# Reordering the first stage of a fused adaLN, block-sparse FFN and mixture-of-experts kernel: token group 0 ahead of token group 1

## The edit

On ScalarE, VectorE and TensorE the calls ahead of the FFN are put in another order. Group 0's `prep_scale`, `normed`, `normed_low` and `top_blocks` now stand ahead of group 1's steps of the same time. Three `l0_up` of group 0 instead of two stand ahead of the loop, and two of them ahead of `prep_var(1)`. `prep_router(1)` with ScalarE's `normed(1)` moves into the loop, and so do four splits: `x_low(2)`, `cond_w_low(2)` and `split_lo(0, 0, 1)` on VectorE, `split_hi(0, 0, 3)` on ScalarE. `top_blocks(1)` moves from behind `hidden(0)` to behind `hidden(2)`. GpSimd's order (`split_lo` of quarter 3, then `normed_low(1)`) stays, and no work is added or removed.

```diff
--- before.py
+++ after.py
@@ -435,17 +435,15 @@
             neck(1)
             mask_part(2)
             deviation(0)
+            split_hi(0, 0, 0)
+            normed(0)
+            split_hi(0, 0, 2)
             x_high(2)
             cond_w_high(2)
-            split_hi(0, 0, 0)
-            normed(0)
             squares(1)
-            split_hi(0, 0, 2)
+            split_hi(0, 0, 1)
             deviation(1)
             blocks_off(0)
-            split_hi(0, 0, 1)
-            normed(1)
-            split_hi(0, 0, 3)
 
             def prepare(g, t):
                 if t == 0:
@@ -469,6 +467,9 @@
                     hidden(t, u, l0_ready, l0_hi)
                     if u == 2 and g:
                         x1_high(g - 1)
+                    if t == 0:
+                        normed(1)
+                        split_hi(0, 0, 3)
                     if t == 3:
                         blocks_off(1)
                         act.activation(ident_r[:, :], ident, ACT.Copy).then_inc(ident_done, 1)
@@ -716,19 +717,16 @@
             centred(0)
             neck_low(1)
             inverse(0)
-            x_low(2)
+            normed(0)
             conditioned(1)
-            normed(0)
+            normed_low(0)
+            split_lo(0, 0, 0)
             centred(1)
-            split_lo(0, 0, 0)
-            normed_low(0)
             dve.wait_ge(root_set, 2)
+            top_blocks(0)
             inverse(1)
-            top_blocks(0)
-            cond_w_low(2)
             split_lo(0, 0, 2)
             normed(1)
-            split_lo(0, 0, 1)
 
             def prepare(g, t):
                 if t == 0:
@@ -765,6 +763,11 @@
                     if u == 2 and g:
                         x1_low(g - 1)
                     if t == 0:
+                        x_low(2)
+                    if t == 1:
+                        cond_w_low(2)
+                        split_lo(0, 0, 1)
+                    if t == 2:
                         top_blocks(1)
                     if t == 5:
                         x_low(3)
@@ -1254,12 +1257,11 @@
             prep_z(1)
             keep_busy(3)
             prep_var(0)
+            prep_scale(0)
             prep_y(1)
-            prep_scale(0)
-            prep_mean(1)
             pe.wait_ge(vec_in, 16)
             prep_router(0)
-            prep_var(1)
+            prep_mean(1)
 
             def l0_up(g, u):
                 if u == 0:
@@ -1289,18 +1291,21 @@
 
 
             l0_up(0, 0)
+            l0_up(0, 1)
+            prep_var(1)
             prep_off(0)
             prep_scale(1)
-            l0_up(0, 1)
-            prep_router(1)
+            l0_up(0, 2)
             pe.wait_ge(block_w_done, 1)
             for g in range(GROUPS):
                 pe.wait_ge(block_x_done, g + 1)
                 for u in range(FC):
                     h = 2 * (g * FC + u)
-                    if g or u >= 2:
+                    if g or u >= 3:
                         l0_up(g, u)
                     l0_mask(g, u)
+                    if h == 4:
+                        prep_router(1)
                     if h == 6:
                         prep_off(1)
                     prepare(2, h - 2 * PREPARED_FROM[2])
```

## The computation

```python
# layer 0, conditioning: one of 8 profiles per batch
z = relu(x @ down_w[id] + down_b[id])                  # 256 -> 128
y = x + z @ up_w[id] + up_b[id]                        # 128 -> 256
xn = (y - mean(y)) * rsqrt(var(y) + 1e-5) * ln_g[id] + ln_b[id]
# layer 0, FFN: each token keeps 4 of 16 blocks of 64 hidden units
idx = top_k(softmax(xn @ router_w.T + router_b), 4)
h = relu(where(block in idx, xn @ w1.T + b1, 0))       # 256 -> 1024
x = x + h @ w2.T + b2                                  # 1024 -> 256
# layer 1: three shared and two typed experts, a gate, then 2 of 8 experts per token
x = x + moe(gated_experts(x))
```

## Baseline

| | |
|---|---|
| device time, median of 3 | 967.81 us |
| profiled execution, own time | 966.21 us |
| its span in the trace | 964.4 us |
| mean granted TensorE clock | 0.971 |
| TensorE busy | 913.5 us (95%) |
| VectorE busy | 534.6 us (55%) |
| ScalarE busy | 490.0 us (51%) |
| GpSimd busy | 234.5 us (24%) |
| chain that ended last, share of TensorE | 90% |

### Profiler output for the unedited kernel

How to read it: one execution, slowest core, us unless ns; L and a number is a source line. 1 busy time by engine, 2 the same in 40 slices (tenths; PEclk the granted TensorE clock), 3 DMA queues, 4 the chain that set the end, 5 groups by cost and what they waited for, 6 DMA issues and landing times.

```text
span 964.4 us, 16076 instructions
## 1 busy us (share of the span) xinstructions
PE 913.5 (95%) x6037; PEld 829.5 (86%) x6037; DVE 534.6 (55%) x929; ACT 490.0 (51%) x797; POOL 234.5 (24%) x135
## 2 busy tenths in 40 slices
PE   6999998999999999999999999982999999999995
PEld 3778776888888888889999999981899999999995
DVE  4754446322232234225467667655677777777772
ACT  4533234322242223225455555532788888888882
POOL 2010003030010000001112333323144444444443
PEclk9799999899999999999999999995899999999998
DMA  7210003979223002004455655404788888888873
GB/s 252 63 54 1 1 1 125 267 177 268 63 88 130 0 1 88 0 0 137 151 165 182 197 176 183 135 34 158 230 231 234 235 229 233 232 230 230 232 177 33
DMA packets 55552, 135.60 MB, mean 141 GB/s; under 512 B 8680, under 2 KB 25832, under 8 KB 55502
## 3 DMA queue, kind: packets, MB, share of 16 engines
q1 hardware_dynamic: 43150, 107.48, 36.6%
q0 software_dynamic: 12352, 27.43, 12.8%
HBM read 105.10 MB, written 29.79 MB: 140 GB/s over the span
## 4 chain that ended last, share of the span: by engine, by line
PE 90%; DVE 4%; DMA 2%; ACT 2%; issue 1%; POOL 0%; POOLq 0%; SPq 0%; DVEq 0%; ACTq 0%
PE bank L1145 28%; PE bank L1147 27%; PE bank L1146 27%; PE bank L1509 1%; PE bank L1446 1%; PE bank L1184 1%; DMA routed_x<-rows,small 1%; PE bank L1274 1%; PE bank L1355 1%; DMA big<-routed_x 1%; PE bank L1192 1%; PE bank L1212 1%; PE bank L1427 1%; DVE big L862 0%; DMA big<-in_xT 0%
## 5 line engine op out<-in xcount | busy, mean ns | idle before, releaser
L1145 PE MATMUL bank<-act_hi,w_hi 128*128 128x256 f32 (+2 forms) x912 | 293.6, 322 | 3.2 <-DVE act_lo L983 1.4
L1147 PE MATMUL bank<-act_hi,w_lo 128*128 128x256 f32 (+2 forms) x912 | 287.2, 315 | 0.0
L1146 PE MATMUL bank<-act_lo,w_hi 128*128 128x256 f32 (+2 forms) x912 | 287.1, 315 | 0.0
L624 DVE SCALAR_TENSOR_TENSOR h_lo<-bank,h_hi 128x512 fp32r<-128x512 f32 x192 | 132.3, 691 | 275.5 <-ACT h_hi L368 275.4
L368 ACT ACTIVATE h_hi<-bank 128x512 fp32r<-128x512 f32 x192 | 114.5, 598 | 328.4 <-PE bank L1147 267.4
L1145 PEld LDWEIGHTS bank<-act_hi,w_hi 128*128 128x128 f32 x912 | 175.3, 192 | 15.9 <-DVE act_lo L983 1.8
L1146 PEld LDWEIGHTS bank<-act_lo,w_hi 128*128 128x128 f32 x912 | 175.6, 193 | 10.1
L1147 PEld LDWEIGHTS bank<-act_hi,w_lo 128*128 128x128 f32 x912 | 175.2, 192 | 10.5
L1145 PE MATMUL bank<-h_hi,w_hi 128*128 128x512 f32 (+1 forms) x512 | 179.3, 350 | 2.7 <-DVE h_lo L624 2.7
L1146 PE MATMUL bank<-h_lo,w_hi 128*128 128x512 f32 (+1 forms) x512 | 172.9, 338 | 0.0
L1147 PE MATMUL bank<-h_hi,w_lo 128*128 128x512 f32 (+1 forms) x512 | 172.8, 337 | 0.0
(11 more groups left out here) (161 smaller groups left out, 946.9 us busy)
## 6 DMA issues: line engine op xcount, KB each, us to landing
raw<-in_w_moe SPq DMA_DIRECT2D x92, 512.0 KB, 4.8
raw<-in_w_ex SPq DMA_DIRECT2D x64, 512.0 KB, 4.0
routed_x<-rows POOLq DMA_DIRECT2D x2, 8385.0 KB, 43.3
raw<-in_w_sh SPq DMA_DIRECT2D x12, 512.0 KB, 4.1
big<-routed_x SPq DMA_DIRECT2D x23, 258.0 KB, 3.9
big<-in_moe_b SPq DMA_DIRECT2D x23, 128.0 KB, 5.4
big<-in_cond_w SPq DMA_DIRECT2D x8, 260.0 KB, 4.0
big<-in_xT SPq DMA_DIRECT2D x4, 512.0 KB, 5.0
```

Source lines behind the costliest of these rows:

```text
L624: dve.scalar_tensor_tensor(h_lo[:, u % RING, :], bank[u % RING][:, :], 0.0, h_hi[:, u % RING, :].bitcast(F32), ALU.max, ALU.subtract).then ...
L1145: pe.matmul(out, a_hi, b_hi, start=start, stop=False, skip_group_check=True)
L1146: pe.matmul(out, a_hi, b_lo, start=False, stop=False, skip_group_check=True)
L1147: return pe.matmul(out, a_lo, b_hi, start=False, stop=stop, skip_group_check=True)
```

## On the chip

Run time went up by 0.65%.

The changed kernel takes 973.8 us, the median of 5 runs (972.44 to 977.19), against 967.97 us (966.89 to 969.48) for the kernel before, measured beside it. The ratio is 1.0065, with a 95% interval of 1.005 to 1.0079: slower by 0.65%, 5.8 us. The profiled execution took 972.44 us, and its span is 970.6 us instead of 964.4.

What follows compares the result with a forecast made beforehand. The prediction took the chain through all engines up to prep_off(1) as the bound, TensorE being continuously busy from there on. Terms of 1.0 + 1.4 + 1.0 = 3.4 us gave 971.2 us, range 967.4 to 974.5.

Steps and rivals of the forecast that it cites:

- The first mask: First FFN mask near 41.7 us instead of 46.34, l0_up(0, 0) starting near 33.4 instead of 36.44: 4.6 us gained.
- The series behind the mask: ScalarE and VectorE work from first mask to prep_off(1), near 11.5 us with hand-overs; prep_off(1) near 53.2 us, 1.0 later.
- The collision with GpSimd: GpSimd's two subtractions fall on VectorE's two splits ahead of top_blocks(1): 1.4 us added.
- The clock: TensorE idles some 5 us ahead of prep_off(1); 1 us added, an estimate, for the lower granted clock around such gaps.
- The sum: prep_off(1) 1.0 us later by the series, 1.4 for the collision, 1.0 for the clock: 3.4 us slower, 971.2 us.
- The way to faster: Mask at 40 us without the low clock, hidden(1) and splits unhindered, prep_off(1) near 49 us: 964.6 us; faster 0.10.

Runs made afterwards that it cites:

- VectorE's late part alone: Kernel before, with cond_w_low(2) and split_lo(0, 0, 1) moved behind hidden(1) and top_blocks(1) behind hidden(2), old front kept: 975.14 us, ratio 1.0072.

## Afterwards

### Why the prediction was right, and where its sizes were off

**The main cause.** The changed kernel took 973.8 us against 967.97 us, ratio 1.0065 (1.005 to 1.0079), because group 1's block choice, `top_blocks(1)`, was put in VectorE's queue behind two weight splits and the `hidden` of one more FFN step. Its inputs were ready at 47.9 us and it began at 54.22 us; TensorE waited 4.19 us for it and ran at half clock (0.50 in 56 to 60 us) behind the wait. With `top_blocks(1)` alone moved ahead of these splits, and the rest of the change kept, the kernel took 966.98 us, ratio 1.0001 (0.999 to 1.0011). With only the splits and `top_blocks(1)` moved in the kernel before, it took 975.14 us, ratio 1.0072 (1.0055 to 1.0089). The one is enough to take the loss away, the other to make it.

**The direction and the mechanism were right.** The prediction was 971.2 us, slower, in 967.4 to 974.5. It said that the time at which `prep_off(1)` starts passes to the end, with the same FFN work ahead of it in both orders; that the first mask comes 4.6 us earlier, which is the gain; and that a longer series on ScalarE and VectorE behind this mask takes more than that back. In the trace the first mask went from 46.34 to 42.75 us, 3.6 us earlier, and `prep_off(1)` from 52.20 to 57.24 us.

**The first mask** was put at 41.7 us and came at 42.75. Of this 1.05 us, 0.78 is the start of the FFN, at 34.18 us for 33.4: the four matmuls of `prep_mean(1)` ahead of it took 3.60 us, in a stretch at a clock of 0.68 (30 to 35 us), where in the kernel before they took 1.98.

**The series behind the mask** was put at 11.5 us without GpSimd. It took 14.49 us (42.75 to 57.24); less the 3.43 us of the next point that is 11.06. Adding up durations row by row held here within half a us.

**The collision with GpSimd was the term most mis-sized: 1.4 us forecast, 3.43 us measured** (2.47 + 3.40 − 2 × 1.22). The prediction had read that one comparison on VectorE, 1.61 us for 0.43, ended just behind GpSimd's subtraction, and added little more than that one stretch of 1.18 us for both splits. With two of each queued the engines took turns: VectorE's first split waited for GpSimd's first subtraction (ended 49.29 us; split 50.38), GpSimd's second waited for that split (3.37 us instead of 2.39), and VectorE's second split waited for that (ended 52.61 us; split 53.70). Each split ended 1.09 us behind a subtraction. That they took turns is read from these ends. The Trainium skill, "SBUF — State Buffer", section "Who interferes with whom", states that a VectorE instruction with two inputs in SBUF and a GpSimd instruction that reads SBUF contend, and that the one that comes second is blocked for the whole of the first. The trace agrees: 3.40 us for a split of 1.22, and 0.69 us, unstretched, for a `hidden` (at 47.30 us), whose first input is in PSUM, while GpSimd was at work. With GpSimd's two subtractions held back until `top_blocks(1)` was done, the splits took 1.21 and 1.22 us and the kernel 970.56 us, ratio 1.0031 (1.002 to 1.0042): about half of the loss.

**The clock was forecast at 1 us and cost 2.4 us in the stretch behind the wait.** After 4.19 us without work TensorE ran at 0.50, 1.2 GHz, and needed 7.02 us from `prep_off(1)` to the fifth mask instead of 4.63. With 18 matmuls on zeros in the wait it needed 4.62. The Trainium skill, "TensorE: Matmul & The Clock Gate", section "What's actually happening", tells of these two levels and of idleness as what throttles the clock; the rows behind this wait agree. How much of the 2.4 us reaches the end stays open. The kernel with these matmuls in the wait took 972.91 us, ratio 1.0053 (1.0036 to 1.0069), which can't be told from the changed kernel; in its one profiled execution the clock fell twice more (0.57 in 94 to 98 us, 0.66 in 134 to 139 us), where that of the changed kernel stayed at 1.00. The kernel with GpSimd held back points to most of it: its `prep_off(1)` was 1.06 us later than before, its fifth mask 3.34 us, and its time 3.2 us longer (970.56 for 967.37).

**The sum.** At `prep_off(1)` the forecast was 2.4 us (1.0 + 1.4), the trace shows 5.04; with the clock 3.4 and 7.43. The errors did not cancel: the first mask, the collision and the clock each came out worse than forecast, and only the series was 0.44 us shorter. The medians differ by 5.8 us, the spans by 6.2.

**That TensorE is continuously busy from `prep_off(1)` on does not hold.** In the changed kernel it waits 2.7 us at the change to the shared experts and, later, 15.7 us for a transfer of `routed_x`. The lateness passes on all the same: the matmul behind the first of these waits starts at 176.13 us for 168.76, still 7.4 us. It is 4.6 us at 283 us and 6.2 us at 484 us. Two changes of the clock account for these two steps: behind that wait it fell in the kernel before and not in the changed kernel, and it fell later where that before did not. Windows of the kernel before, then of the changed kernel (stretch and length, busy us of TensorE, its weight loads, VectorE, ScalarE and GpSimd, granted clock, DMA share, GB/s):

```profile
170.00:180.00 10.00, 10.00 (x35) 7.99 (x35) 2.44 (x3) 2.14 (x3) 0.00 (x0) 0.76 1.03 199
...
460.00:470.00 10.00, 10.00 (x86) 10.00 (x85) 4.42 (x5) 4.79 (x7) 2.40 (x1) 1.00 0.36 110
```

```profile
177.40:187.40 10.00, 10.00 (x46) 8.27 (x45) 4.49 (x5) 3.73 (x6) 0.00 (x0) 1.00 1.03 234
...
465.00:475.00 10.00, 10.00 (x73) 10.00 (x72) 3.30 (x4) 4.79 (x7) 2.41 (x1) 0.83 0.28 93
```

The kernel with `top_blocks(1)` alone moved forward has the clock of the changed kernel at both places (1.00 in 170 to 180 us, 0.84 in 460 to 470 us), and the time of the kernel before. So these two steps are not what parts it from the changed kernel: between the two, the fifth mask differs by 5.65 us (64.26 for 58.61) and the profiled span by 5.3 us (970.6 for 965.3). Whether the kernel before has its own clock there in every execution, its one profile doesn't tell.

**The way to faster did not come about.** It asked for a first mask at 40 us and for splits that wait for nobody; the mask came at 42.75 us and the splits lasted 3.43 us longer.

**The front of the change is worth nothing by the time.** With group 0 ahead of group 1 kept and `top_blocks(1)` alone moved forward, TensorE never waits at `prep_off(1)`, and the ratio is 1.0001 (0.999 to 1.0011). The FFN's earlier start was used up on both engines: on TensorE the router moved in between and the matmuls behind it ran at a clock of 0.50 (48 to 52 us), so that the fourth mask came at 53.17 us; on VectorE `top_blocks(1)` ended at 53.14 us, with one comparison at 1.91 us beside GpSimd for 0.42 alone. `prep_off(1)` then starts at 53.61 us, against 52.20 before.

### What to carry to other kernels

Starting the bulk work earlier gains nothing if the next link of a latency chain, which the bulk work cannot run past, is moved back in another engine's queue: look for the instruction that releases the busy engine, and put what is not needed soon behind it. When work is moved, read what the other engine of a contending pair does at the new time, and price every instruction of a queue that alternates, not one. An idle gap on TensorE can cost more than its length: behind the one of 4.19 us came a stretch at half clock that took 2.4 us more.

### What the runs showed of the hardware beyond that

- VectorE and GpSimd, each with two subtractions from SBUF queued, took turns, and both were stretched: GpSimd's second from 2.39 to 3.37 us, VectorE's from 1.22 to 2.47 and 3.40 us.
- The clock that fell at the router in the changed kernel (0.68 in 44 to 48 us, 0.50 in 48 to 52 us) cost nothing there, since TensorE then waited for VectorE: with GpSimd held back the clock stayed at 1.00 in 44 to 48 us, the fourth mask came 3.7 us earlier (48.92 for 52.66), and TensorE waited 3.94 us all the same.
- The same wait of 2.7 us at the change to the shared experts left the clock at 0.76 over 170 to 180 us in the kernel before and at 1.00 behind it in the changed kernel; in the profiles of the four other kernels it was 1.00 three times and once 0.66 (over 5 us).
- The clock also fell without a wait. In the kernel with matmuls on zeros it was 0.57 in 94 to 98 us, though TensorE had waited for nothing since 58 us; with VectorE's late part alone in the kernel before it was 0.57 in the same stretch, and in the changed kernel 1.00.
